# When the state-space filter is prepared: after windowed attention instead of during the first experts

## The chip, the cores and the metric

One core of a Trainium2 chip runs the whole program. It has five engines with a queue of instructions each: TensorE (PE in the rows: matrix products), VectorE (DVE), ScalarE (ACT), GpSimd (POOL), and SyncE (SP), which here only starts DMA transfers. Each engine does its instructions in the order in which they stand in its queue. The metric is device time in microseconds (us) of one execution.

## The reference

The program is a network of 16 stages over `x` of 4 x 2 sequences, 128 wide. Each stage is `x = x + stage(layernorm(x))`:

```python
x = x + _L0_attn_a_ref(_layernorm(x), ...)     # mamba
x = x + _L0_ffn_ref(_layernorm(x), ...)        # experts: 8 experts, 2 chosen for each token
x = x + _L0_attn_b_ref(_layernorm(x), ...)     # linear attention
x = x + _L0_ffn_ref(_layernorm(x), ...)        # the same experts again
x = x + _L1_attn_a_ref(_layernorm(x), ...)     # windowed attention, convolutions of 4 taps
x = x + _L1_ffn_ref(_layernorm(x), ...)        # channel mix
x = x + _L1_attn_b_ref(_layernorm(x), ...)     # delta rule, with a causal convolution of 64 taps
x = x + _L1_ffn_ref(_layernorm(x), ...)        # channel mix again
x = x + _L2_attn_a_ref(_layernorm(x), ...)     # state space (below)
...                                            # seven more stages
```

The change is about the ninth stage. Its core is a linear recurrence for each of 256 channels:

```python
def step(h, xt):
    h = jnp.einsum('cnm,bcm->bcn', A, h) + B_ssm[None] * xt[:, :, None]
    y = jnp.einsum('bcn,cn->bc', h, C_ssm)
    return (h, y)
```

Since `A`, `B_ssm` and `C_ssm` don't depend on `x`, the kernel turns this into a convolution whose filter has the value C A^t B at lag t. For 256 lags it makes A^16 by four squarings, 16 rows C A^(16 j) (`back`) and 16 columns A^s B (`ahead`), and multiplies these. This is "the preparation of the filter".

In the delta rule two computations run at once: the solve of a unit lower triangular system for each chunk (TensorE, with VectorE and ScalarE copying its results), and part of the 64-tap convolution, as 34 scaled copies by ScalarE (`product`) which GpSimd adds up (`long`).

## The kernel before

The batch is cut into four pairs of sequences. Stream a computes pairs 0 and 2, stream b pairs 1 and 3; each stage of a stream handles both its pairs, so the delta rule runs twice, once for each pair, with the streams beside each other. `PHASE_ONE` (line 2881) lists the first eight stages.

Each stage is written as one generator for each engine, which yields whenever it waits. `Weave.run` (line 304) decides the order: it keeps a clock for each engine, and takes next the lane (stream, engine) that can start first. The clocks come from costs written in the program, such as line 173, `cost = 0.1 + n / 460 if pool else 0.065 + n / 960`, for n columns in us, with a common clock `shared` for VectorE and GpSimd where no operand is in PSUM. Lanes of rank `BEHIND` lose ties: they get an engine that would otherwise wait half a microsecond or more. The order so found is fixed when the program is built.

The preparation is `prepare` (line 2098). On VectorE it is 32 pairs of `tensor_tensor` into `product` and `tensor_reduce` into `power` (four squarings), 15 pairs for `back`, 8 pairs for `filter`, and a clearing: 112 instructions with a copy. On GpSimd it is a copy and 15 rounds of 5 instructions on `terms` and `ahead`: 76. On SP it is three stores of the filter to the DRAM tensor `lags`. It is added with rank `BEHIND`, and begins when the weights `l2p` (288 KB) are loaded. `filter_loads` (line 3045) is a lane of SP, also `BEHIND`, that loads them, and behind the stores of the filter the weights `l1a` (2120 KB) of windowed attention. Loads for the first stages are issued by `first_loads` (line 3030).

Memory ties these together. The filter's tiles (`product`, `power`, `filter`, ...) and `l2p` lie in a region of SBUF (line 2954 to 2957) that also holds `l1a` and `masks`, and, later, the ring of filter windows that `state_space` reads. `m.ring_free` (line 2995) is the condition under which the ring may be filled: both streams have counted 8 finished parts, windowed attention being the last user. Names in the rows: `held_l2p`, `held_l1a` are those weights; `rows_x_a`, `rows_x_b` the DRAM rows into which tokens are scattered by expert, `xg` the rows read back, `ring_a`, `ring_b` the experts' matrices; `back<-rows_y_a` are also the gathers of the experts' results; `yn`, `nT`, `y` the solve; `mixT` the first instructions behind it.

Of the kernel before, what the change touches and what calls it, by code (L numbers as in the profile page):

```python
# [2878 lines left out]


PHASE_ONE = (mamba, experts, linear_attention, experts, windowed_attention, channel_mix, delta_rule, channel_mix)
FINISHED = {"mamba": 2, "experts": 6, "window": 8, "end": 14}
PHASE_TWO = (low_rank_linear, mixed_attention, low_rank_linear, causal_attention_a, deep_network,
             causal_attention_b, deep_network)

# [43 lines left out]
def build(m):  # L2929
    low = Arena(m, LOW_END, HIGH_END - LOW_END)  # L2930
    held = {}
# [54 lines left out]
    streams = (A, B)  # L2986
# [6 lines left out]
    A.begin, B.begin = (x_in, 16), (x_in, 16)  # L2993
    m.channels_free = (A.x_done, FINISHED["end"])
    m.ring_free = [(st.x_done, FINISHED["window"]) for st in streams]
    ffn_free = [(st.x_done, FINISHED["experts"]) for st in streams]
    m.streamed = [A.x_done, B.x_done]
# [8 lines left out]
    for st, pairs in ((A, (0, 2)), (B, (1, 3))):  # L3006
        layers[st.name] = []
        for layer in PHASE_ONE:
            if layer is experts:
                layers[st.name].append(experts(m, st, [x(k) for k in pairs]))  # L3010
            else:
                layers[st.name] += [layer(m, st, x(k)) for k in pairs]
        assert st.xs == FINISHED["end"]
        layers[st.name].append(project_channels(m, st, [(x(k), k, None) for k in pairs]))
# [13 lines left out]
            done[k] = (st.x_done, st.xs)  # L3028

    def first_loads(sp):  # L3030
        order = ("const", "masks", "l0a", "rows", "ffn", "route", "l0b", "l1f", "l1b")
        for group in order:
            src = m.a[group]
            if group == "rows":
                src = src.to_broadcast([P, src.shape[1]])
            sp.dma_start(held[group][:, :], src).then_inc(m.load[group], 16)
            if group == "const":
                sp.dma_start(keep.x[:, :, :], m.a["x"].rearrange("b (h p) d -> p (b h) d", p=P)).then_inc(x_in, 16)
        lines = lambda q: q.rearrange("(p r) d -> p (r d)", p=P)
        for st in streams:  # L3040
            sp.dma_start(lines(st.routing.x[0:ROUTED, :]), lines(m.a["zeros"])).then_inc(m.rows_clear, 16)
            sp.dma_start(lines(st.routing.y[ROUTED:, :]), lines(m.a["zeros"][0:CHOICES * P, :])).then_inc(m.rows_clear, 16)
        yield sp.wait_ge(m.made_16, 6)

    def filter_loads(sp):
        for st in streams:
            yield sp.wait_ge(st.x_done, FINISHED["mamba"])
        sp.dma_start(held["l2p"][:, :], m.a["l2p"]).then_inc(m.load["l2p"], 16)
        yield sp.wait_ge(m.filter_stored, 48)
        sp.dma_start(held["l1a"][:, :], m.a["l1a"]).then_inc(m.load["l1a"], 16)  # L3050

    def late_loads(sp):
        for free in ffn_free:
# [194 lines left out]
```

## Time and profile before

| | us |
|---|---|
| three runs, median (lowest, highest) | 2887.07 (2886.2, 2894.78) |
| the profiled execution, its own time | 2887.07 |
| its span, first to last instruction | 2885.8 |
| mean granted TensorE clock, as a share of 2.4 GHz | 0.892 |

Where the stages that matter stand, by the starts of their instructions in the trace:

| us from the span's start | what runs |
|---|---|
| 338 to 390 | gates and routing of the first experts; `l2p` lands at 341.5 |
| 388.75 to 440 | scatters of the first experts |
| 445 to 545 | matrix loop of the first experts |
| 544.5 to 569 | gathers of stream a |
| 569 to 684 | linear attention and the gates of the second experts |
| 684 to 726 | scatters of the second experts |
| 742 to 845 | their matrix loop with both streams |
| 873 to 1344 | windowed attention; the first load of the state-space ring is issued at 1344.4 |
| 1344 to 1410 | channel mix |
| 1410 to 1443 | convolutions of the delta rule, first pairs |
| 1443 to 1532 | first solve |
| 1689 to 1778 | second solve |
| 1943.6 | the first matrix product that reads the ring |

A row of windows gives for a stretch of time how long each engine was busy in it, with the number of instructions that started; the granted clock is a share of the full one. A row of a tile gives the shortest, median and longest duration of the instructions of one kind that read or write it. In a timeline the number in brackets is the idle time of the engine before the instruction and what ended it.

### The profile page before, as it was taken

The numbers are of one execution on the slowest core, as the hardware profiler recorded it, in microseconds if no ns is written. First come the engines' busy times: TensorE is split into PE (matmuls) and PEld (weight loads), VectorE is DVE, ScalarE is ACT, GpSimd is POOL, SyncE is SP. The second block draws the span as 40 slices with busy tenths as digits, with TensorE's granted clock in tenths as the row PEclk, the third lists the DMA queues.
The fourth block names the chain that finished last, engine by engine and source line by source line (L and its number), as shares of the span: only waits on it lengthen the run. The fifth ranks groups of instructions, "written<-read, shape, count | busy, mean of one in ns | idle before, by whom it ended". The sixth has DMA issues, their size and how long they took to land.

```text
span 2885.8 us, 40933 instructions
## 1 busy us (share of the span) xinstructions
PE 2243.0 (78%) x15598; PEld 1461.0 (51%) x15598; DVE 1824.5 (63%) x3594; ACT 1345.5 (47%) x2535; POOL 653.7 (23%) x610
## 2 busy tenths in 40 slices
PE   4868738665884887887798599676689889689888
PEld 1222328643872554555497278355454554454554
DVE  6989997898336996996847655663742432642331
ACT  4545313231334886886673564353443353344242
POOL 1737681313023221220091055000100100100000
PEclk9999969877886998998898699678799999899899
DMA  4000037502763111111000000002000000000000
GB/s 150 0 0 0 5 101 211 157 11 91 222 184 102 44 42 26 45 42 50 35 1 1 0 1 1 0 2 82 1 1 1 1 1 8 1 2 1 1 1 8
DMA packets 70709, 117.80 MB, mean 41 GB/s; under 512 B 9617, under 2 KB 46225, under 8 KB 70161
## 3 DMA queue, kind: packets, MB, share of 16 engines
q1 hardware_dynamic: 64112, 104.69, 12.1%
q0 software_dynamic: 4096, 8.40, 0.9%
q8 instruction: 123, 2.02, 0.3%
q10 hardware_dynamic: 2304, 2.10, 0.3%
q14 instruction: 74, 0.60, 0.1%
HBM read 84.61 MB, written 16.78 MB: 35 GB/s over the span
## 4 chain that ended last, share of the span: by engine, by line
PE 33%; DVE 11%; issue 4%; ACT 3%; DMA 1%; SPq 1%; POOL 1%; DVEq 0%; POOLq 0%; ACTq 0%
PE ps L148 29%; PE ps L157 4%; DVE wide_q L188 3%; SPq L231 1%; DMA ring<-lags 1%; DVE outT L194 1%; DVE conv L185 1%; DVE x L179 1%; DVE stats L203 1%; DVE stat L188 1%; POOL long L179 1%; DVE centred L179 0%; ACT L166 0%; ACT L165 0%; ACT k L166 0%
## 5 line engine op out<-in xcount | busy, mean ns | idle before, releaser
L185 DVE SCALAR_TENSOR_TENSOR conv<-conv_in,held_l1a,conv 128x512 f32<-128x512 f32 x288 | 238.0, 846 | 21.0 <-ACT conv L166 18.2
L179 POOL TENSOR_TENSOR long<-long,product 128x512 f32<-128x512 f32 x136 | 167.8, 1277 | 280.8 <-ACT product L166 280.3
L209 POOL MEMSET wide_q<- 128x1536 f32 x8 | 11.0, 1378 | 871.3 <-DVE stream_b L182 813.8
L179 POOL TENSOR_TENSOR part<-state,c_rows 128x512 f32<-128x512 f32 x128 | 161.0, 1284 | 72.3 <-issue 53.2
L179 POOL TENSOR_TENSOR qk<-conv,held_const 128x512 f32<-128x512 f32 x64 | 90.2, 1410 | 343.7 <-DVE conv L185 343.7
L148 PE MATMUL ps<-part,held_const 128*128 128x512 f32 x256 | 147.0, 658 | 13.2 <-POOL part L179 8.4
L188 DVE TENSOR_REDUCE wide_q<-ps 128x4 f32<-128x512 f32 (+1 forms) x128 | 113.8, 952 | 54.9 <-PE ps L148 54.9
L191 DVE TENSOR_TENSOR_SCAN state<-decay,ps 128x512 f32<-128x512 f32 x128 | 146.9, 1194 | 0.0
L166 ACT ACTIVATE probs<-ps 128x768 f32<-128x768 f32 x128 | 96.5, 808 | 91.0 <-PE ps L148 90.8
L166 ACT ACTIVATE grown<-ps,held_route 128x512 f32<-128x512 f32 x92 | 63.2, 687 | 122.9 <-PE ps L148 106.2
L179 DVE TENSOR_TENSOR x<-x,ps 128x512 f32<-128x512 f32 x44 | 30.1, 684 | 138.7 <-PE ps L148 131.6
L194 DVE COPY outT<-ps 128x256 f32<-128x256 f32 x64 | 27.0, 422 | 135.4 <-PE ps L148 135.0
L148 PE MATMUL ps<-a,held_l3f 128*128 128x512 f32 x256 | 111.6, 593 | 0.4 <-DVE a L185 0.4
L148 PE MATMUL ps<-b,held_l3f 128*128 128x512 f32 x256 | 111.3, 592 | 0.0
L182 DVE TENSOR_SCALAR grown<-grown 128x512 f32<-128x512 f32 x92 | 39.5, 430 | 109.2 <-ACT grown L166 103.1
L148 PE MATMUL ps<-yn,nT 128*128 128x64 f32 (+2 forms) x640 | 107.5, 299 | 0.4 <-ACT nT L166 0.2
L166 ACT ACTIVATE product<-v_in,held_l1b 128x512 f32<-128x512 f32 x136 | 95.0, 718 | 21.2 <-POOL long L179 20.4
L166 ACT ACTIVATE probs<-ps,k_inv 128x192 f32<-128x192 f32 (+1 forms) x256 | 80.3, 397 | 31.0 <-PE ps L148 28.9
L148 PEld LDWEIGHTS ps<-yn,nT 128*128 128x128 f32 x640 | 91.4, 191 | 1.1 <-ACT nT L166 1.0
L148 PE MATMUL ps<-bc,pick 96*128 96x512 bf16 x128 | 51.1, 405 | 52.3 <-DVE state L191 45.6
L148 PE MATMUL ps<-kT,qT 32*128 32x128 f32 (+1 forms) x1024 | 62.9, 361 | 36.0 <-DVE wide_q L188 35.9
L166 ACT ACTIVATE c_rows<-ps 128x512 f32<-128x512 f32 x64 | 38.2, 597 | 109.7 <-PE ps L148 103.8
(503 smaller groups left out, 6012.1 us busy)
## 6 DMA issues: line engine op xcount, KB each, us to landing
ring_a<-in_experts SPq DMA_DIRECT2D x46, 512.0 KB
ring_b<-in_experts SPq DMA_DIRECT2D x46, 512.0 KB
turned<-conv SPq DMA_DIRECT2D x256, 64.0 KB
ring<-lags SPq DMA_DIRECT2D x64, 128.0 KB
held_l3f<-in_l3f SPq DMA_DIRECT2D x1, 2824.0 KB
xg<-rows_x_a SPq DMA_DIRECT2D x10, 256.0 KB
xg<-rows_x_b SPq DMA_DIRECT2D x10, 256.0 KB
rows_y_a<-y SPq DMA_DIRECT2D x10, 256.0 KB, 5.4
```

What stands on the lines that cost most here:

```text
L148: ins = self.real.matmul(out, lhsT, rhs, **kw)
L157: return self.array(self.real.transpose(out, a, ident), 0.109)
L166: return self.sent(self.real.activation(out, a, func, **kw), 0.13 + columns(out) / 1150, 0.14)
L179: return self.vector(self.real.tensor_tensor(out, a, b, op), columns(out), out, a, b)
L182: return self.vector(self.real.tensor_scalar(out, a, p, q, *ops), columns(out) // 2 + 40, out, a)
L185: return self.vector(self.real.scalar_tensor_tensor(out, a, p, b, first, second), columns(out) + 60, out, a, b)
L188: return self.sent(self.real.tensor_reduce(out, a, axis, op, **kw), 0.065 + columns(a) / 960, 0.13)
L191: return self.sent(self.real.tensor_tensor_scan(out, a, b, first, one, two), 0.04 + columns(out) / 480, 0.13)
L194: return self.vector(self.real.tensor_copy(out, a), columns(out), out, a)
L203: return self.sent(self.real.bn_stats(out, a), 0.065 + columns(a) / 960, 0.13)
L209: return self.vector(self.real.memset(out, value), columns(out) // 2, out)
L231: return Sent(self, self.real.dma_start(out, a), self.engine.free + 2.2 + n / 180e3)
```

## The change

`l1a` is now loaded at the start, between `l0b` and `l1f`. `filter_loads` waits for `ring_free` (both streams through windowed attention) in place of the streams' second finished part (both pairs through mamba), and loads `l2p` alone. The entry "mamba" of `FINISHED` is no longer used and is gone.

```diff
--- before.py
+++ after.py
@@ -2879,7 +2879,7 @@
 
 
 PHASE_ONE = (mamba, experts, linear_attention, experts, windowed_attention, channel_mix, delta_rule, channel_mix)
-FINISHED = {"mamba": 2, "experts": 6, "window": 8, "end": 14}
+FINISHED = {"experts": 6, "window": 8, "end": 14}
 PHASE_TWO = (low_rank_linear, mixed_attention, low_rank_linear, causal_attention_a, deep_network,
              causal_attention_b, deep_network)
 
@@ -3028,7 +3028,7 @@
             done[k] = (st.x_done, st.xs)
 
     def first_loads(sp):
-        order = ("const", "masks", "l0a", "rows", "ffn", "route", "l0b", "l1f", "l1b")
+        order = ("const", "masks", "l0a", "rows", "ffn", "route", "l0b", "l1a", "l1f", "l1b")
         for group in order:
             src = m.a[group]
             if group == "rows":
@@ -3043,11 +3043,9 @@
         yield sp.wait_ge(m.made_16, 6)
 
     def filter_loads(sp):
-        for st in streams:
-            yield sp.wait_ge(st.x_done, FINISHED["mamba"])
+        for free in m.ring_free:
+            yield sp.wait_ge(*free)
         sp.dma_start(held["l2p"][:, :], m.a["l2p"]).then_inc(m.load["l2p"], 16)
-        yield sp.wait_ge(m.filter_stored, 48)
-        sp.dma_start(held["l1a"][:, :], m.a["l1a"]).then_inc(m.load["l1a"], 16)
 
     def late_loads(sp):
         for free in ffn_free:
```

The instructions are the same; the order changes on every engine. Three places, first with the program before and then with the changed one. GpSimd's queue ahead of the scatters of the first experts (`part` is the end of mamba), before:

```order
L179 TENSOR_TENSOR part_457<-state_456,c_rows_454 128x512 x4
L194 COPY ahead_95<-held_l2p_86 128x2x16
L179 TENSOR_TENSOR terms_98<-held_l2p_86,ahead_95 128x512
L179 TENSOR_TENSOR terms_98<-terms_98 128x32x8
L179 TENSOR_TENSOR terms_98<-terms_98 128x32x4
```

and GpSimd's queue in the changed program behind windowed attention's last `qk`, where all 76 instructions of the preparation now stand in one piece, ending so ahead of the additions of the delta rule (307 is stream a's, 624 stream b's):

```order
L179 TENSOR_TENSOR terms_98<-terms_98 128x32x4
L179 TENSOR_TENSOR terms_98<-terms_98 128x32x2
L179 TENSOR_TENSOR ahead_95<-terms_98 128x2x16
L179 TENSOR_TENSOR long_307<-long_307,product_324 128x512 x9
L179 TENSOR_TENSOR long_624<-long_624,product_641 128x512
L179 TENSOR_TENSOR long_307<-long_307,product_324 128x512
L179 TENSOR_TENSOR long_624<-long_624,product_641 128x512
```

What moved: the whole preparation of GpSimd, and stream b's first addition now comes behind nine of stream a's, where before it came behind two.

VectorE's queue in the first solve (`yn_322` and `y_321` stream a's, `yn_639` stream b's), before:

```order
L194 COPY yn_322<-ps 128x4x128
L179 TENSOR_TENSOR yn_322<-y_321,ps 128x2x4x32
L194 COPY yn_639<-ps 128x4x128
L179 TENSOR_TENSOR yn_639<-y_638,ps 128x2x4x32
L194 COPY yn_322<-ps 128x4x128
L179 TENSOR_TENSOR yn_322<-yn_322,ps 128x4x64
```

and in the changed program:

```order
L188 TENSOR_REDUCE power_94<-product_97 128x64
L179 TENSOR_TENSOR product_97<-held_l2p_86 128x1024
L194 COPY yn_639<-ps 128x4x128
L179 TENSOR_TENSOR yn_639<-y_638,ps 128x2x4x32
L179 TENSOR_TENSOR y_321<-yn_322,ps 128x256
L188 TENSOR_REDUCE power_94<-product_97 128x64
L194 COPY yn_639<-ps 128x4x128
L179 TENSOR_TENSOR yn_639<-yn_639,ps 128x4x64
```

Instructions of the preparation now stand between those of the solve. In the whole order of VectorE, three of the 32 pairs on `power` come in channel mix, 15 in the first solve, 14 between it and the second; of the shorter ones about 10 pairs on `back` and the 8 on `filter` come after the second solve's first instruction.

SP's queue at the start of the second experts (`xg_566` is stream b's), before:

```order
L231 DMA lags<-product_97 128x127 x2
L231 DMA lags<-filter_93 128x2x256
L226 TENSOR_LOAD rows_242
L226 ISA x2
L231 ISA
L231 DMA ring_a_58<-in_experts 128x1024
L231 DMA held_l1a_84<-in_l1a 128x4240
```

and in the changed program behind windowed attention's last transfers (`turned`), near the end of SP's queue:

```order
L231 DMA turned_588<-conv_587 32x512 x8
L231 DMA turned_271<-conv_270 32x512 x8
L231 DMA turned_588<-conv_587 32x512 x8
L231 DMA held_l2p_86<-in_l2p 128x576
L231 DMA lags<-product_97 128x127 x2
L231 DMA lags<-filter_93 128x2x256
L231 DMA ring_87<-lags 128x1x256 x64
```

The stores and the load of `l1a` are gone from between the second experts' loads; the load of `l1a` is now the ninth instruction of SP's queue. The only loads of SP behind the filter's stores are now those of the ring and the final stores of `x`.

## Rows read from the trace of the kernel before

**Rows 1.** The page, part 1: busy time, share and instructions of each engine

```profile
PE 2243.0 (78%) x15598; PEld 1461.0 (51%) x15598; DVE 1824.5 (63%) x3594; ACT 1345.5 (47%) x2535; POOL 653.7 (23%) x610
```

**Rows 2.** Windows, VectorE on tile product: us, busy (count), clock, DMA, GB/s

```profile
338.00:730.00 392.00, 144.99 (x111) 0.78 0.35 107
569.00:684.00 115.00, 19.36 (x22) 0.78 0.04 12
```

**Rows 3.** Tile product: ns min/median/max, first and last start us

```profile
L188 DVE TENSOR_REDUCE power<-product x32: 1205/1214/1221, 390.4 to 553.5; 128x64 f32<-128x1024 f32 x32
L179 DVE TENSOR_TENSOR product<-power x24: 1872/1907/1946, 413.8 to 550.6; 128x1024 f32<-128x1024 f32 x24
L179 DVE TENSOR_TENSOR product<-power,back x15: 992/1019/1047, 554.9 to 664.2; 128x512 f32<-128x512 f32 x15
L179 DVE TENSOR_TENSOR product<-back,ahead x8: 1216/1224/1226, 668.1 to 709.1; 128x1024 f32<-128x1024 f32 x8
```

**Rows 4.** Windows, GpSimd on tile terms: columns as in rows 2

```profile
341.00:389.00 48.00, 40.85 (x62) 0.87 0.01 2
439.00:449.00 10.00, 6.92 (x13) 0.55 0.71 200
```

**Rows 5.** Windows: PE, PEld, DVE, ACT, POOL busy, clock, DMA, GB/s

```profile
338.00:390.00 52.00, 35.16 (x180) 24.01 (x178) 49.93 (x153) 13.46 (x23) 42.26 (x64) 0.86 0.05 13
455.00:527.00 72.00, 72.00 (x651) 70.28 (x651) 66.62 (x83) 32.71 (x67) 0.00 (x0) 1.00 0.80 238
569.00:684.00 115.00, 70.80 (x348) 51.09 (x348) 110.16 (x346) 32.57 (x76) 17.24 (x16) 0.78 0.04 12
754.00:826.00 72.00, 72.00 (x652) 70.26 (x651) 32.52 (x59) 32.60 (x67) 0.00 (x0) 1.00 0.80 239
1344.00:1384.00 40.00, 25.22 (x93) 18.26 (x93) 26.03 (x95) 20.64 (x34) 0.00 (x0) 0.67 0.26 89
1443.00:1532.00 89.00, 84.73 (x776) 82.85 (x775) 40.97 (x81) 62.99 (x100) 83.71 (x68) 1.00 0.01 1
1600.00:1630.00 30.00, 12.76 (x51) 7.95 (x50) 21.75 (x71) 7.96 (x18) 0.00 (x0) 0.60 0.00 1
1689.00:1778.00 89.00, 85.05 (x782) 83.12 (x781) 41.21 (x80) 63.02 (x100) 83.49 (x68) 1.00 0.00 1
```

**Rows 6.** Timeline of VectorE in routing: start, us, instruction

```profile
340.77 0.85 DVE L182 TENSOR_SCALAR stream_b<-x,moments,rstd 128x128 f32<-128x128 f32 x3
344.61 2.77 DVE L182 TENSOR_SCALAR tok<-x,moments,rstd 128x128 f32<-128x128 f32 x4
```

**Rows 7.** Windows, scatters (line 216), first and second experts

```profile
388.00:441.00 53.00, 41.62 (x32) 0.63 0.45 147
684.00:726.00 42.00, 31.45 (x32) 0.54 0.50 157
```

**Rows 8.** Timelines of VectorE and GpSimd during the first scatters

```profile
391.61 1.88 DVE L179 TENSOR_TENSOR product<-held_l2p 128x1024 f32<-128x1024 f32 x1
392.78 1.56 POOL L216 DMA_INDIRECT rows_x_a<-stream_a,slots  x1 [0.31 <-issue]
```

**Rows 9.** Tile back: gathers of stream a, durations in ns, starts

```profile
L221 POOL DMA_INDIRECT back<-rows_y_a,slots x32: 940/945/2546, 544.5 to 861.8; - x32
```

**Rows 10.** Second experts' start: timelines of SP, PE; the load's landing

```profile
733.64 7.77 SPq L231 DMA_DIRECT2D xg<-rows_x_b  x6
742.44 1.08 PE L157 MATMUL ps<-held_const,xg 128*128 128x128 f32 x4 [5.98 <-issue]
held_l1a<-in_l1a SPq DMA_DIRECT2D x1, 2120.0 KB, 8.6
```

**Rows 11.** Tile held_l1a: VectorE's convolution, durations in ns

```profile
L185 DVE SCALAR_TENSOR_TENSOR conv<-conv_in,held_l1a,conv x288: 733/747/1771, 876.8 to 1326.1; 128x512 f32<-128x512 f32 x144
```

**Rows 12.** Timeline of VectorE in the first solve, with the wait before

```profile
1494.69 0.69 DVE L194 COPY yn<-ps 128x512 f32<-128x512 f32 x1 [1.66 <-PE ps L148]
```

**Rows 13.** The page, part 5: the additions long, busy us, mean ns, idle before

```profile
L179 POOL TENSOR_TENSOR long<-long,product 128x512 f32<-128x512 f32 x136 | 167.8, 1277 | 280.8 <-ACT product L166 280.3
```

## The prediction

> **What bounds the kernel now.** I read the page first. TensorE is busy for 78% of the span and VectorE for 63% [rows 1]; neither is full overall, so what moving work is worth has to be read stretch by stretch. Next I asked for the preparation's own instructions. On VectorE, those that write or read the tile `product` take 144.99 us between 338 and 730 us [rows 2]: 32 products of about 1.9 us (8 on the matrix as loaded, 24 like those of the rows on its powers), each followed by a reduction of 1.21 us, then 15 pairs and 8 pairs with shorter products [rows 3]. On GpSimd its 75 operations are busy for 40.85 + 6.92 = 47.8 us [rows 4]; with some 0.1 us between two of them that is 55 us when nothing interrupts it. Third, the table of windows [rows 5] says what stands beside it now and what will. Now: routing 338 to 390 (VectorE 49.93 of 52 us), the scatters, the first experts' matrix loop 455 to 527 (VectorE 66.62, TensorE 72.00 of 72), and linear attention with the next gates (110.16 of 115). Then: channel mix from 1344 (VectorE 26.03 of 40), the two solves of the delta rule (40.97 of 89 and 41.21 of 89) and the stretch between them.
>
> **What the change removes.** All sums go by the profiled execution, 2887.07 us with a span of 2885.8, which is also the median.
>
> *Routing.* One product goes, and GpSimd's `terms` go. With them on GpSimd, four small scalings took 2.77 us where three took 0.85 at another moment of the same stretch, a fourth more being 1.1 [rows 6]; there are few such places and TensorE is busy for 35 of the 52 us. I take 6 us, between 3 and 10.
>
> *Scatters.* The 32 scatters of the first experts hold GpSimd for 41.62 us and of the second for 31.45 [rows 7]. One row shows why: the scatter that starts at 392.78 inside the product of 391.61 to 393.49 takes 1.56 us [rows 8], where the second experts' mean is 31.45 / 32 = 0.98. The difference of the two rows is 10 us, and GpSimd's next block of `terms` and the gathered rows start as much earlier: 11 us, between 5 and 13.
> The Trainium skill ("SBUF — State Buffer", Who interferes with whom) says that a VectorE instruction with two SBUF inputs contends with a GpSimd instruction that reads SBUF, and that a reduction does not; the trace agrees (1.56 us beside the product). By the rule the products hold up GpSimd's additions in the solve too, which makes the forecast's 23 us there; a chip without it would make 0 of them and 2886 in all.
>
> *Matrix loop.* 72.00 us of TensorE in 72 us with 66.62 us of VectorE beside it, and 72.00 in 72 with 32.52 in the second experts, which have no preparation [rows 5]. So 34 us of VectorE leave this loop and give nothing: TensorE hid them.
>
> *Gathers.* Two of them took up to 2.5 us instead of 0.94 [rows 9], and VectorE's products stood ahead of the weighted sums: 3 us, between 0 and 5.
>
> *Linear attention and gates.* 22 instructions, 19.36 us [rows 2], leave a VectorE that is busy for 110.16 of 115 us [rows 5]. At most all 19.4 come back. Parts of it sit in gaps (4.8 us idle), and the waits on TensorE beside it (70.80 of 115) do not shrink: 9 us, from 4 to 19.
>
> *Second experts' start.* SP first waits for the filter's stores to land, then issues the 2120 KB load of `l1a`, and only at 733.64 the six loads of gathered rows, which take it 7.77 us; TensorE stood 5.98 us until 742.44 [rows 10]. Both go. The next matrices' clock and loads still have to come: 7 us, from 1 to 14.
>
> Gains: 6 + 11 + 0 + 3 + 9 + 7 = **36 us**, from 13 to 61.
>
> The early load of `l1a` costs nothing that I can find: it stands behind `const`, `x` and all that the first four stages read; the last place where it could hold something is the clearing of the row buffers behind it, which is wanted only at 388.75. It gets 0, at worst 8.6 us (its time from issue to landing [rows 10]).
>
> **What the change adds.** The load of `l2p` waits for both streams to have passed windowed attention, near 1344 us. The order puts the preparation so: three product and reduction pairs (9.3 us) in channel mix; fifteen pairs, 15 x (1.9 + 1.21) = 46.6 us, in the first solve; 48 us between the solves (14 pairs and the first of the short ones); the other 37 us in the second solve. Nothing waits for the filter before 1943 us, and the end of it at about 1800 to 1840 leaves 100 us: the stores and the ring loads behind them cost 0.
>
> *Channel mix and convolutions, 1344 to 1443.* VectorE's 26.03 of 40 us leave room for 9.3. But all of GpSimd's 55 us now run there, and VectorE's `SCALAR_TENSOR_TENSOR` with two SBUF tiles took 1.77 us at most where 0.747 is the median [rows 11]. About 27 such instructions meet a GpSimd one, each up to 1 us, some beside gaps: 8 us, from 2 to 20.
>
> *First solve.* This is the main term. A step of it is a VectorE copy of 0.69 us with a sum behind it, and before them up to 1.66 us of waiting for TensorE [rows 12]; by VectorE's time there is room, 40.97 + 46.6 = 87.6 of 89 us. GpSimd has none: 83.71 of 89 us in 68 additions `long`, of 1.28 us each, back to back [rows 5, 13]. Each reads two SBUF tiles, as each product does. If the two exclude each other, 15 products hold GpSimd for 15 x 1.9 = 28.5 us, and 83.7 + 28.5 = 112 us for 89: 23 us late. Each product in turn waits half an addition (0.64 us), so VectorE has 87.6 + 9.6 = 97 for 89. `mixT` (line 1859) waits for the last `long`, and ScalarE makes its operands in the same queue as the solve's `nT`, so that a late `long` also holds the solve. I take 23 us. Bounds: 0, if VectorE's gaps and two streams' slack cover all; 35, if VectorE's waits are added.
>
> *Between the solves, 1532 to 1689.* 48 us of it meet gates and short chains of small instructions (VectorE 21.75 of 30 us in 1600 to 1630 [rows 5]); there 21.75 + 16 is 8 more than 30. With products of 1.9 us in front of instructions that a chain waits for: 15 us, from 5 to 30.
>
> *Second solve.* 10 products of 1.02 and 8 of 1.22 us hold GpSimd for 20 us, where 83.49 of 89 us are taken [rows 3, 5]: 20 - 5.5 is 14; some of it falls behind the last addition. 12 us, from 0 to 20.
>
> Costs: 8 + 23 + 15 + 12 = **58 us**, from 7 to 105. The forecast is 2887.07 - 36 + 58 = **2909 us**.
>
> **Rivals.** *The solve hides it.* TensorE sets the solve (84.73 of 89 us) and VectorE is idle for half of it. Then the first solve costs 5 or less, the second 3, the rest 12: 20 against 36, so 2871 us. For it speaks the matrix loop, where 34 us cost nothing; against it, that loop had an idle GpSimd (0.00 us) and this one a full one. It decides if `long` stays near 84 us of 89.
> *They cancel.* Gains as summed, costs of 36, since the preparation fills gaps between the solves: 2887 us.
> *The gains stay away.* This is the other end: routing and linear attention are bound by TensorE and short waits, so that only scatters and the experts' start give something (18 us), and the costs are as forecast: 2927 us. The same time comes if the streams, which the order now runs one behind the other in the delta rule (nine additions of one stream ahead of the other's first), also lose their overlap.
> *The change doesn't do what it says* would be a preparation that is not later. The order shows it later, so I give that nothing.
>
> **Chances.** Forecast (2896 to 2920) 0.42; hidden 0.24 (2860 to 2878); cancelling 0.14; gains away or streams apart 0.20 (2920 to 2950). A difference of 0.3%, 8.7 us, is what can be told from no change. Faster 0.24, same 0.14, slower 0.62. The range for 8 in 10 is 2866 to 2938; the likeliest case alone is 2896 to 2920.
>
> **What would show it.** In the profile after: GpSimd's scatters of the first experts at about 31.5 us for 32; TensorE's first use of the second experts' rows without the 6 us wait; VectorE below 95 of 115 us in linear attention. The 72 us loop unchanged in length. In the first solve: `long` with durations up to 3 us beside the products, products over 2 us, and 68 additions from first to last in 105 to 115 us instead of 84. I am wrong if `long` still ends within 90 us of its start, or if the end of windowed attention comes less than 20 us earlier than before.

## The result, and the profile after

The changed kernel takes 2963.51 us (median of 4 runs, 2954.96 to 2974.65), the kernel before 2890.93 (4 runs, 2886.2 to 2896.72). The ratio is 1.0252, with a 95% interval of 1.0206 to 1.0299: slower by 72.6 us, where 22 were forecast, and outside the range given. The profiled execution took 2966.11 us, its span is 2964.8, 79.0 more than before.

The page of the changed kernel, parts 1, 2 and 5 (compare [rows 1, 13]):

```profile
PE 2304.6 (78%) x15598; PEld 1493.1 (50%) x15598; DVE 1867.4 (63%) x3594; ACT 1350.0 (46%) x2542; POOL 691.4 (23%) x610
...
POOL 1727340404042212217680084000000100100000
PEclk8989969786968998997997689678799999899899
...
L179 POOL TENSOR_TENSOR long<-long,product 128x512 f32<-128x512 f32 x136 | 211.4, 1576 | 203.1 <-ACT product L166 195.8
```

The same 136 additions take GpSimd 1576 ns on average instead of 1277, and 43.6 us more in all (211.4 after 167.8). The preparation is in the part of the program that was foreseen; its products, from the rows of the tile `product` in the changed kernel (ns min/median/max, first and last start; [rows 3] are before):

```profile
L179 DVE TENSOR_TENSOR product<-power x24: 1864/2026/3070, 1478.9 to 1672.7; 128x1024 f32<-128x1024 f32 x24
L179 DVE TENSOR_TENSOR product<-power,back x15: 1016/1152/1953, 1676.0 to 1794.7; 128x512 f32<-128x512 f32 x15
L179 DVE TENSOR_TENSOR product<-back,ahead x8: 1218/1321/2285, 1800.8 to 1837.8; 128x1024 f32<-128x1024 f32 x8
```

To see where the 79 us come up, I follow the first start of the same instruction through both traces. Here are the two streams' `mixT` behind each solve and their start into the second delta rule. Timeline of VectorE, before:

```profile
1532.94 2.48 DVE L179 TENSOR_TENSOR mixT<-ps,held_const 128x512 f32<-128x512 f32 x4 [0.64 <-PE ps L148]
1535.63 2.42 DVE L179 TENSOR_TENSOR mixT<-ps,held_const 128x512 f32<-128x512 f32 x4
...
1624.31 1.12 DVE L182 TENSOR_SCALAR stream_a<-x,moments,rstd 128x128 f32<-128x128 f32 x4 [0.60 <-ACT rstd L166]
1631.13 1.11 DVE L182 TENSOR_SCALAR stream_b<-x,moments,rstd 128x128 f32<-128x128 f32 x4
...
1778.56 2.48 DVE L179 TENSOR_TENSOR mixT<-ps,held_const 128x512 f32<-128x512 f32 x4 [0.64 <-PE ps L148]
1781.24 2.42 DVE L179 TENSOR_TENSOR mixT<-ps,held_const 128x512 f32<-128x512 f32 x4
```

and after:

```profile
1542.00 2.48 DVE L179 TENSOR_TENSOR mixT<-ps,held_const 128x512 f32<-128x512 f32 x4
1558.89 2.48 DVE L179 TENSOR_TENSOR mixT<-ps,held_const 128x512 f32<-128x512 f32 x4
...
1656.31 1.11 DVE L182 TENSOR_SCALAR stream_a<-x,moments,rstd 128x128 f32<-128x128 f32 x4
1680.33 1.11 DVE L182 TENSOR_SCALAR stream_b<-x,moments,rstd 128x128 f32<-128x128 f32 x4
...
1816.92 2.47 DVE L179 TENSOR_TENSOR mixT<-ps,held_const 128x512 f32<-128x512 f32 x4
1842.56 2.48 DVE L179 TENSOR_TENSOR mixT<-ps,held_const 128x512 f32<-128x512 f32 x4 [0.45 <-PE ps L148]
```

The first row of each pair is stream a's, the second stream b's. Before, they are 2.7, 6.8 and 2.7 us apart. After, they are 16.9, 24.0 and 25.6 us apart. The table adds the first starts of a few more tiles. A shift is after minus before, in us; where the streams have a row each, it is stream b's, the later one:

| place | before | after | shift |
|---|---|---|---|
| experts, first `xg` on TensorE | 418.68 | 411.83 | -6.8 |
| second experts, first scatter | 684.21 | 670.74 | -13.5 |
| windowed attention, first product | 873.0 | 857.3 | -15.7 |
| channel mix, `rest` | 1343.6 | 1327.9 | -15.7 |
| first addition `long` | 1442.8 | 1432.7 | -10.1 |
| stream b's `mixT`, first solve | 1535.63 | 1558.89 | +23.3 |
| stream b into the second delta rule | 1631.13 | 1680.33 | +49.2 |
| stream b's `mixT`, second solve | 1781.24 | 1842.56 | +61.3 |
| state space, first product of the ring | 1943.6 | 2013.5 | +69.9 |
| end of the span | 2885.8 | 2964.8 | +79.0 |

So 15.7 us were gained ahead of windowed attention, and 85.6 lost between 1344 and 1944 us of before's time. The last 9 arise behind the first product of the ring; a kernel with before's order shows such a step too (below), and I don't count it to the change. Nor is it the clock: in the windows from 1344 to 1944 us the granted clock is 0.83 before and 0.82 after.

### The profile page after: what moved, and what is told of

Its sections match the earlier page's. It is cut to its first block and busy times, and to the rows that moved or that the text cites. A ratio compares the mean times of both kernels' runs of the same rounds, so it can differ in the third digit from the quotient of the medians.

```text
span 2964.8 us, 40949 instructions
## 1 busy us (share of the span) xinstructions
PE 2304.6 (78%) x15598; PEld 1493.1 (50%) x15598; DVE 1867.4 (63%) x3594; ACT 1350.0 (46%) x2542; POOL 691.4 (23%) x610
## 5 line engine op out<-in xcount | busy, mean ns | idle before, releaser
L179 POOL TENSOR_TENSOR long<-long,product 128x512 f32<-128x512 f32 x136 | 211.4, 1576 | 203.1 <-ACT product L166 195.8
L148 PE MATMUL ps<-yn,nT 128*128 128x192 f32 (+2 forms) x640 | 115.6, 314 | 19.7 <-DVE yn L179 18.5
L166 ACT ACTIVATE product<-v_in,held_l1b 128x512 f32<-128x512 f32 x136 | 92.7, 715 | 20.2 <-POOL long L179 14.5
```

The lines of the kernel that those rows point to most:

```text
L148: ins = self.real.matmul(out, lhsT, rhs, **kw)
L166: return self.sent(self.real.activation(out, a, func, **kw), 0.13 + columns(out) / 1150, 0.14)
L179: return self.vector(self.real.tensor_tensor(out, a, b, op), columns(out), out, a, b)
```

## The experiments

All times are medians, each beside runs of the kernel before (medians of 2890.9 to 2894.7); a ratio is that to the kernel before with its 95% interval. The first kernels take work out, or change its kind, and leave the order alone.

**late_no_prep** and **early_no_prep**: the changed kernel and the kernel before, whose preparation's instructions are copies of one column at the same place in the queues; the plan's cost of each is kept, so that the order of all other instructions is the same. One of the three pairs (`...` stands for code left out):

```diff
-  yield step(ve.tensor_tensor(made, ..., ALU.mult))
-  yield step(ve.tensor_reduce(b.power[...], made, X, ALU.add))
+  yield step(ve.vector(ve.real.tensor_copy(b.product[:, 0, 0, 0:1], w.s_A[:, 0:1]), 1024, A))
+  yield step(ve.sent(ve.real.tensor_copy(b.product[:, 0, 0, 0:1], w.s_A[:, 0:1]), 0.065 + 1024 / 960, 0.13))
```

> The changed kernel with the order of every engine kept, but the preparation's 111 VectorE and 75 GpSimd instructions replaced by copies of one column (some 0.06 and 0.1 us each); the filter is zeros. This leaves the computation of the filter out. Theory A (what was underpriced is the preparation's own time and its exclusion with GpSimd in the delta rule, channel mix included): all of the loss goes, and with the 16 us gained ahead of windowed attention the time is 2865 to 2875. Theory B (the new order itself, with stream a ahead of stream b, costs much even where the preparation is empty): 2890 to 2920. Theory C (the late filter stores and the ring loads behind them cost at the state space stage, 6 us of the 79): the shift between 1985 and 2080 us stays.

> The kernel before with its order kept and the preparation's instructions replaced in the same way (the filter is zeros). It prices the preparation where it stood. The prediction's sum said 36 us less than before, 2855; the shift seen at the start of windowed attention in the changed kernel says 16 to 20, so 2868 to 2872, if the early position of l1a and the stores add nothing.

Measured: late_no_prep 2912.24 us (1.0065, 1.0040 to 1.0089), early_no_prep 2888.21 (0.9978, 0.9961 to 0.9994). Taking the work out gives 51 us in the late place and some 6 in the early one, less than either figure expected there (36 by my sum, 16 to 20 by the trace). So it had been all but hidden. late_no_prep is as theory B had it, and 24 us slower than early_no_prep, though little of the work is left in either: VectorE's copies take 0.15 us each, 16.62 us in all in late_no_prep and 16.54 in early_no_prep, GpSimd's 24.04 and 16.66 us. What differs is the order, with the place of these copies in it, and the load of `l1a`. The 51 us are therefore a lower figure for the work. (The profiled execution of early_no_prep reads the ring at 1939.0, 4.6 us before the kernel before, and has a span of 2895.0, 9.2 above it: the step behind the ring that I left aside comes with the old order too, so the 5.8 us of it that late_no_prep keeps do not speak for theory C.) Its streams are apart like the changed kernel's (VectorE's timeline of late_no_prep):

```profile
1513.45 2.48 DVE L179 TENSOR_TENSOR mixT<-ps,held_const 128x512 f32<-128x512 f32 x4 [1.01 <-PE ps L148]
1528.00 2.48 DVE L179 TENSOR_TENSOR mixT<-ps,held_const 128x512 f32<-128x512 f32 x4
...
1779.11 2.48 DVE L179 TENSOR_TENSOR mixT<-ps,held_const 128x512 f32<-128x512 f32 x4 [1.60 <-PE ps L148]
1801.88 2.48 DVE L179 TENSOR_TENSOR mixT<-ps,held_const 128x512 f32<-128x512 f32 x4 [0.45 <-PE ps L148]
```

**late_dve_only**: VectorE's part whole, GpSimd's 75 instructions as copies of one column.

> The changed kernel, same order, VectorE's part of the preparation whole, GpSimd's 75 instructions replaced by copies of one column (ahead is zeros, so the filter is wrong). Theory A: GpSimd's part costs only in channel mix and the convolutions before 1443 us, about 8 to 10 us, so 2950 to 2956. If the time falls by 20 or more, GpSimd's part had pushed the additions of the delta rule.

Measured: 2953.80 us (1.0205, 1.0169 to 1.0242), 9.7 less than the changed kernel, as theory A said: GpSimd's part costs 10 us.

**late_no_lock**: each product becomes a reduction of the same length, with one SBUF input (for the long ones 26 elements to one; `...` stands for code left out).

```diff
-  yield step(ve.tensor_tensor(made, ..., ALU.mult))
+  yield step(ve.vector(ve.real.tensor_reduce(b.product...[:, 0:64], b.product...[:, 256:256 + 1664]..., X, ALU.add), 1024, A))
```

> The changed kernel, same order, where each product of the preparation (two SBUF inputs) is a reduction of the same length, from one SBUF input (26, 13 or 16 elements to one instead of a product, so the filter is wrong; one clearing more). VectorE's time stays, the exclusion with GpSimd goes. If the exclusion is what holds the additions and the solve: 35 to 45 us less than the changed kernel, 2918 to 2930. If VectorE's time in its in-order queue is what costs: within 10 us of it, 2950 to 2965.

Measured: 2947.88 us (1.0184, 1.0148 to 1.0221), 15.6 less. That lies between the two expectations: the exclusion is real but is about a third of the 51 us. (This kernel has one clearing more on VectorE, 3.47 us at the start of channel mix, and its first addition comes 5.7 us later than the changed kernel's; from there to the first product of the ring it is 19.3 us shorter.) The rows of the two kernels, the additions `long` and then a window of 89 us from the first of them (columns as in [rows 5]). late_no_lock:

```profile
L179 POOL TENSOR_TENSOR long<-long,product x136: 1262/1278/1712, 1438.4 to 1807.4; 128x512 f32<-128x512 f32 x136
...
1438.00:1527.00 89.00, 81.84 (x696) 75.03 (x696) 83.70 (x107) 56.81 (x97) 78.20 (x61) 1.00 0.00 1
```

and the changed kernel:

```profile
L179 POOL TENSOR_TENSOR long<-long,product x136: 1254/1282/3003, 1432.7 to 1819.7; 128x512 f32<-128x512 f32 x136
...
1432.00:1521.00 89.00, 75.58 (x624) 68.97 (x624) 84.47 (x93) 53.61 (x89) 87.02 (x53) 0.98 0.00 1
```

An addition may take 3.0 us with products beside it and 1.7 without, and 61 additions start in the 89 us instead of 53. In both kernels VectorE is busy for 84 of 89 us, where it was 40.97 before [rows 5]. What is left without the exclusion I put down to VectorE's time, 25 us by the difference (51 - 10 - 16); no run shows this part by itself, nor that the parts add.

**late_unplanned** and **early_unplanned**: the preparation is gone from the plan as well; one clearing makes the filter. The list scheduler then orders the main work as if nothing else were there.

```diff
-        step = Steps(s.step)
-        ...                       # all of the preparation on VectorE; GpSimd's program is not added
+        ve.memset(b.filter[:, :, :], 0.0).then_inc(s.cleared)
```

> The changed kernel without the preparation in the plan: the filter is one clearing, so the order of the main work is what the list scheduler finds when it need not make room (this leaves the computation of the filter out). Theory B (the planner's room for the preparation drives stream b 20 to 30 us behind stream a, and uneven streams cost some 36 us in the delta rule): 2870 to 2880, stream b 5 to 8 us behind a at the second delta rule, about 36 less than late_no_prep, which has the same work in the changed kernel's order. If the order makes no difference: 2905 to 2915.

> The kernel before (its waits and the place of l1a) without the preparation in the plan; the filter is one clearing. late_unplanned began windowed attention 18 us earlier than before, early_no_prep (same lack of work, the order of before) only 3. If the 15 us are the order that the planner made to fit the preparation in: 2868 to 2876, as late_unplanned (2872). If they are the place of l1a: 2884 to 2890.

Measured: late_unplanned 2872.30 us (0.9932, 0.9905 to 0.9959), and 2867.42 when repeated (late_unplanned_2, below). late_no_prep has the same main work and takes 40 us more, in which its copies (16.62 us of VectorE) are contained. The clock is not in it: from 1344 to 1944 us it is 0.83 in both. VectorE's timeline of late_unplanned shows the streams together:

```profile
1514.57 2.48 DVE L179 TENSOR_TENSOR mixT<-ps,held_const 128x512 f32<-128x512 f32 x4 [0.65 <-PE ps L148]
1517.25 2.42 DVE L179 TENSOR_TENSOR mixT<-ps,held_const 128x512 f32<-128x512 f32 x4
...
1763.35 2.48 DVE L179 TENSOR_TENSOR mixT<-ps,held_const 128x512 f32<-128x512 f32 x4 [0.64 <-PE ps L148]
1766.03 2.42 DVE L179 TENSOR_TENSOR mixT<-ps,held_const 128x512 f32<-128x512 f32 x4
```

early_unplanned took 2853.00 us (0.9845, 0.9807 to 0.9883), less than either expectation. Against it the kernel before pays 38 us for its preparation (41 beside its own runs of the kernel before), of which early_no_prep showed 6 as work; the rest comes with the order there too. This also explains the gain. late_unplanned reaches windowed attention as early as the changed kernel, because in the late plan nothing has to be fitted in at the experts: its first product starts at 856.4 us in late_unplanned, at 857.3 in the changed kernel, and at 869.4 in early_no_prep; in early_unplanned, which loads `l1a` where the kernel before does, behind the filter, at 855.0.

**early_l1a_later**: the kernel before, with the 2120 KB load moved behind stream b's gathered rows.

```diff
         yield sp.wait_ge(m.filter_stored, 48)
+        yield sp.wait_ge(B.routing.w_loaded[0], 176)
         sp.dma_start(held["l1a"][:, :], m.a["l1a"]).then_inc(m.load["l1a"], 16)
```

> The kernel before, with the load of l1a held back until the seventh load of stream b's matrices in the second experts, so that SP issues stream b's gathered rows first. In early_no_prep, with the preparation emptied, windowed attention began only 3 us earlier, in the changed kernel 16; if the 12 between them are the 2120 KB load and its wait at the start of the second experts: 8 to 12 us less than before, 2880 to 2886. If they come from the order in linear attention and the gates: within 4 us of before.

Measured: 2894.62 us (0.9996, 0.9976 to 1.0016): nothing. TensorE's timeline at the same place as in [rows 10]:

```profile
741.78 1.08 PE L157 MATMUL ps<-held_const,xg 128*128 128x128 f32 x4 [3.70 <-issue]
```

So the load made only 2.3 of the 5.98 us, and those were not on the path: windowed attention starts at 875.5 us, where it started at 873.0 before.

**late_true_cost** and **early_true_cost**: the plan knows that the 32 long products take 1.9 us (`longer` replaces `tensor_tensor` for them).

```diff
+    def longer(self, out, a, b, op):
+        return self.vector(self.real.tensor_tensor(out, a, b, op), 1.75 * columns(out), out, a, b)
```

> The changed kernel with the 32 long products priced in the plan at their measured 1.9 us instead of 1.13. Theory A (the loss comes from underpriced products placed in gaps too short for them): 2930 to 2945. Theory B (making room is what skews the streams; a true price makes the skew larger, eleven additions of stream a come first now instead of nine): no gain, 2955 to 2980.

> The kernel before with the 32 long products priced at 1.9 us in the plan. In the changed kernel this gave 29 us. In the early place VectorE's extra time is hidden by the matrix loop: between 10 us less and 3 us more than before, 2880 to 2895.

Measured: late_true_cost 2934.68 us (1.0156, 1.0128 to 1.0183), 29 less than the changed kernel, as theory A said; early_true_cost 2936.75 (1.0149, 1.0119 to 1.0179), 43 more than before, a miss. Its order is another from the first experts on, and the streams reach the second delta rule at 1647 and 1674 us, 27 apart instead of 7. A truer price changes the order everywhere, for good or ill.

**late_paced**, **late_paced_fast** and **early_paced**: the whole preparation, at a planned cost of 0, the next instruction ready so many us after the last (late 4.0; 1.8 on VectorE and 2.5 on GpSimd; early 1.5).

```diff
+    def paced(self, ins):
+        return self.sent(ins, 0.0, 4.0 if self.engine.name == "POOL" else 4.0)
```

> The changed kernel with the whole preparation, its output the reference's. Only the planner's numbers for it differ: each of its instructions costs 0 and the next may follow 4 us later, so that they are spread thinly over 1344 to 1800 us and the main work keeps the order it has without them. Theory B: the work itself costs less than in the changed kernel, since streams stay even: 2895 to 2925. If it is the work, not the order, that costs: 2940 to 2965, as the changed kernel.

> As late_paced, with 1.8 us to the next instruction of VectorE in the plan and 2.5 of GpSimd instead of 4, so that the filter is finished before the second solve ends. late_paced was 10 us behind the kernel before at 1900 us and lost 89 more because its filter came at 1991. If that reading is right: 2890 to 2920, faster than the changed kernel by 45 or more, with both streams 7 us apart at the second delta rule. If the thin spreading itself is bad: above 2950.

> The kernel before, with the preparation planned as costing nothing and its next instruction ready 1.5 us later, so that the main work keeps the order it has without the preparation. The work costs 6 us there when the order is kept (early_no_prep). If the order of the main work is what costs in the early place too: 2874 to 2884, faster than before. If the room made by the planner is what hides the work: 2890 to 2905.

Measured: late_paced 2997.10 us (1.0378, 1.0344 to 1.0412). Its filter was late, which I had overlooked: the last `filter` starts at 1991 us and TensorE waits for the ring. The row of the tile `filter` and the waits from 1930 to 2060 us (us in total, times, longest):

```profile
L2140 DVE TENSOR_REDUCE filter<-product x8: 1219/1220/1220, 1973.4 to 1991.0; 128x64 f32<-128x1024 f32 x8
...
PE ps L148 <- DMA ring<-lags: 83.5, 9, 57.4
```

late_paced_fast took 2931.60 us (1.0107, 1.0071 to 1.0143): its filter is ready by 1812 us and its streams are 6.9 us apart at the second delta rule, but the gain is 32 and not 45 or more. early_paced took 2903.56 (1.0014, 0.9987 to 1.0041), no faster than before. Even streams alone are not enough: placed without regard to gaps, the work costs 59 us in late_paced_fast against late_unplanned, and 51 in early_paced against early_unplanned. In the early place the plan does better, with 38 us for work and order together; in the late place it does worse, with 91.

**skew_small** and **skew_large**: late_unplanned, with stream b held back in the plan. No preparation is in them at all.

```diff
+                    if lane.rank == 2 and 8 <= len(self.finished[2]) < 14:
+                        ready += 0.1
```

This is skew_small; skew_large has 0.5.

> late_unplanned (no preparation planned or done, the filter is one clearing) with one number more in the plan: between windowed attention and the end of phase one, stream b counts as ready 0.1 us later. VectorE's mixT of the two streams stand then 3 rows apart in the first pair and 30 in the second (2 and 2 without it, 17 and 32 in the changed kernel). If unevenness of the streams is what the order costs: 15 to 30 us more than late_unplanned (2887 to 2902). If the 40 us of late_no_prep come from elsewhere in its order: within 6 us of late_unplanned.

> As skew_small with 0.5 us: mixT 51 rows apart in the first pair and 115 in the second, more than in the changed kernel. If unevenness costs by its amount: 35 to 70 us more than late_unplanned, 2907 to 2942. If it costs nothing or saves (streams in different stages want different engines): 2860 to 2880.

> late_unplanned once more, beside the two skewed kernels on the same chip: 2866 to 2876. early_unplanned, which has the same order of TensorE, ScalarE, VectorE and GpSimd, took 2853, with a granted clock of 1.00 behind the first solve where late_unplanned had 0.50; a time near 2853 here would say that the difference is from run to run and not from the place of the loads.

Measured: late_unplanned_2 2867.42 us (0.9907, 0.9876 to 0.9939), skew_small 2887.98 (0.9974, 0.9949 to 0.9999), skew_large 2939.72 (1.0164, 1.0119 to 1.0208): 21 and 72 us more than late_unplanned_2, 16 and 67 more than late_unplanned. VectorE's timeline, `mixT` of the second solve, skew_small:

```profile
1751.65 2.48 DVE L179 TENSOR_TENSOR mixT<-ps,held_const 128x512 f32<-128x512 f32 x4 [0.85 <-PE ps L148]
1782.52 2.48 DVE L179 TENSOR_TENSOR mixT<-ps,held_const 128x512 f32<-128x512 f32 x4 [0.89 <-PE ps L148]
```

and skew_large:

```profile
1746.36 2.48 DVE L179 TENSOR_TENSOR mixT<-ps,held_const 128x512 f32<-128x512 f32 x4 [0.52 <-PE ps L148]
1867.95 2.48 DVE L179 TENSOR_TENSOR mixT<-ps,held_const 128x512 f32<-128x512 f32 x4 [2.35 <-PE ps L148]
```

The first of the pair comes some 12 to 17 us earlier than in late_unplanned (1763.35) and the last 16 and 102 later. A stream that is ahead wins little, and the stage behind, which needs all four pairs, waits for the last: its first product of the ring comes at 1942.4 and 2001.4 us instead of 1925.7. So holding one stream back costs, with nothing else added. How much of the 40 us of late_no_prep is this stays open: its streams are 14.6 and 22.8 us apart, skew_small's 4.9 and 30.9 for 21 us, and the copies and other changes of the order have a part too.

## Why the prediction was wrong

The direction was right, the size was not: the gains were put too high, and the cost of the new order was put at nothing. The prediction's own sign of being wrong came true: windowed attention ends 15.7 us earlier than before, and not 20 or more.

*Gains, 36 us in the sum, 15.7 in the trace.* Routing with the scatters: 17 forecast, 6.8 measured. GpSimd's first 32 scatters did lose 10.5 us of busy time against [rows 7]; windows of line 216 in the changed kernel:

```profile
385.00:437.00 52.00, 31.13 (x32) 0.57 0.45 142
670.00:712.00 42.00, 30.71 (x32) 0.59 0.50 161
```

But TensorE's first gathered rows came only 6.8 us earlier and its matrix loop 5.5. Gathers, linear attention and gates: 12 forecast, 6.7 measured, though VectorE fell to 94.94 of 115 us as foreseen. The second experts' start: 7 forecast, 2.2 measured. There the wait of 5.98 us is gone, and others stand in its place. TensorE's timeline before:

```profile
725.60 2.08 PE L148 MATMUL ps<-ring_a,hidden 128*128 128x128 f32 x8 [8.19 <-issue]
```

and after:

```profile
716.23 2.08 PE L148 MATMUL ps<-ring_a,hidden 128*128 128x128 f32 x8 [11.27 <-DVE hidden L185]
727.66 0.46 PE L148 MATMUL ps<-xgT,ring_a 128*128 128x128 f32 x2 [2.37 <-DMA ring_a<-in_experts]
```

Together 13.64 us instead of 14.17. I had priced the wait at its face, where another ended just behind it; that the other gains fell short for the same reason is likely, but not shown. And early_no_prep shows that even the 15.7 are mostly not the work (6 us in all) but the order that the plan had made around it. The matrix loop was right: 72.00 of 72 us of TensorE, with 32.45 on VectorE instead of 66.62. The windows of the changed kernel for the loop and for linear attention with its gates (columns as in [rows 5]):

```profile
450.00:522.00 72.00, 72.00 (x652) 70.26 (x650) 32.45 (x58) 32.32 (x66) 0.00 (x0) 1.00 0.80 239
559.00:674.00 115.00, 73.59 (x355) 53.50 (x356) 94.94 (x334) 33.17 (x77) 18.19 (x19) 0.75 0.08 23
```

*First solve, 23 us.* Stream a's `mixT` lost 19.2 us from the first `long` on (1432.7 to 1542.00 against 1442.8 to 1532.94), stream b's 33.4. The additions took up to 3003 ns beside products, as foreseen, but the 68 of them took 122.8 us, beyond the 105 to 115 forecast; they ended, in GpSimd's timeline, with

```profile
1547.00 8.49 POOL L179 TENSOR_TENSOR long<-long,product 128x512 f32<-128x512 f32 x4 [3.93 <-ACT product L166]
```

and stream b's `mixT` at 1558.89 comes behind them.

*Between the solves and second solve, 15 and 12 us.* Measured for stream b 25.9 and 12.1, then 8.6 more up to the ring, where I had 0. Channel mix was 5.6 for 8.

The same stretches of stream b in four kernels, in us, from the first starts of these tiles:

| stretch | before | late_unplanned | late_no_prep | after |
|---|---|---|---|---|
| first `long` to `mixT` | 92.8 | 92.7 | 105.3 | 126.2 |
| to the second delta rule | 95.5 | 98.6 | 115.5 | 121.4 |
| to the second `mixT` | 150.1 | 150.2 | 158.4 | 162.2 |
| to the ring | 162.4 | 159.7 | 164.5 | 170.9 |
| sum | 500.8 | 501.1 | 543.7 | 580.8 |

From late_no_prep to after is the work: 20.9 us in the first solve, 5.9 between the solves, 3.8 and 6.4 behind. With the 10.0 us by which the first `long` comes later (1432.7 against 1422.7) that is 47 us, where the forecast had 58. From late_unplanned to late_no_prep, with its copies, is the order: 12.6, 16.9, 8.2 and 4.8 us, where the forecast had nothing.

So the step that failed outright is the one on the order. I read from it what stands in each gap, and summed the time of the preparation against the gaps; that nine additions of stream a now stood ahead of stream b's first I named as a rival at 0.20 together with another case, and at 2920 to 2950. It is not a rival to the sum but a further term in it. With late_unplanned as the base the changed kernel's 91 us split into 40 for the order and 51 for the work (10 GpSimd's part, 16 the exclusion, the other 25 put down to VectorE's time); the kernel before pays 38, of which 6 are work. The difference of the two, 53, and the 19 us between the two unplanned kernels make the 72, as they must. These 19 go with what the change does to the loads: the last section.

The exclusion itself was right, and the Trainium skill's rule ("SBUF — State Buffer", Who interferes with whom) holds here in both halves: products with two SBUF inputs stretched GpSimd's additions to 3003 ns, reductions of the same length left them at 1712 at most, as copies did (1722 in late_no_prep).

## What to carry to other kernels

Where a scheduler fits background work into gaps, its price is the work and also the order that it leaves to the rest: run the kernel once with the work emptied and the order kept, and once without it in the plan; here these gave 51 and 40 us. Look how long what stands in for the emptied work takes: here 16.62 us of VectorE stayed in the 40. Two streams that share engines must be looked at for their distance at each stage, in the order as well as in the trace, and a distance that grows is a cost to add to the sum. Before crediting a removed wait, look for the one that ends next behind it.

## What the runs showed of the hardware

early_unplanned and late_unplanned have the same order on TensorE, ScalarE, GpSimd and, but for two clearings, VectorE. They differ in when SP loads `l1a` and `l2p` and stores the filter (`l1a` at 350.5 us in the first and at 8.1 in the second), and by 19 us (2853.00 and 2872.30). Windows of 5 us and then of 20 us behind the first solve, early_unplanned:

```profile
1515.00:1520.00 5.00, 3.04 (x24) 2.51 (x24) 4.40 (x12) 1.37 (x3) 0.00 (x0) 1.00 0.00 0
1515.00:1535.00 20.00, 17.89 (x172) 15.36 (x172) 15.98 (x59) 2.17 (x4) 0.00 (x0) 1.00 0.00 1
```

late_unplanned:

```profile
1516.00:1521.00 5.00, 3.11 (x17) 2.30 (x18) 4.32 (x12) 1.09 (x2) 0.00 (x0) 0.73 0.00 0
1516.00:1536.00 20.00, 18.11 (x105) 13.81 (x106) 11.19 (x38) 2.28 (x4) 0.00 (x0) 0.57 0.00 0
```

and late_unplanned_2, the same kernel again, at the same place behind its first `mixT`, which starts 6.9 us later:

```profile
1523.00:1543.00 20.00, 18.14 (x107) 13.92 (x109) 11.25 (x38) 2.28 (x4) 0.00 (x0) 0.57 0.00 0
```

TensorE pauses alike in both kernels, with 3.04 and 3.11 us busy in the first 5. In the first it keeps the full 2.4 GHz and does 172 matmuls in 20 us; in the second it falls to 1.2 GHz for most of the window, and 105 fit in with the same busy time. The repeated kernel does the same. From 1344 to 1944 us the clock is 0.87 in early_unplanned and 0.83 in late_unplanned. All 10 times of late_unplanned and its repeat (2864.58 to 2882.09) lie above all 4 of early_unplanned (2843.54 to 2861.42), beside runs of the kernel before that agree (medians of 2891.64 to 2893.92), so chance from run to run is unlikely. How the place of the loads and stores acts on the clock behind the solve no run shows, and early_unplanned has one trace. It is the largest thing that these experiments leave unexplained, and larger than all but one term of the prediction's sum.
